# Constant matrix products into free banks: in the first FFN and ahead of the second attention's first heads

## What was changed

A helper multiplies a constant tile of ones (bf16, 128x128 weights against 512 columns) into a PSUM bank, n times; nothing reads the product. It is called in eight places of TensorE's program, and nothing else is changed.

```diff
+            def keep_busy(n, bank):
+                for _ in range(n):
+                    mm(ps[:, bank, :], onesb[:, :], onesb[:, :].unsqueeze(1).to_broadcast([P, 4, P]))
...
                 if t + 2 < CH:
                     turn_attn(t + 2)
+            keep_busy(5, 6)
             turn(1, 0, 4)
+            keep_busy(9, 6)
             turn(1, 1, 5)
+            keep_busy(11, 6)
...
             for t in (2, 3):
                 pe.wait_ge(hT_ready, CH + t - 1)
                 turn(1, t, 4 + t % 2)
+            keep_busy(5, 6)
             turn_hot(0)
...
                     pe.wait_ge(hid_ready, NG * CH)
                     turn2(0, 0)
+                    keep_busy(3, 2)
                     project_values(0)
+                    keep_busy(6, 2)
                 pe.wait_ge(hsel_ready, t + 1)
...
                     if i == CT // 2 - 1 and t + 1 < CH:
+                        if t + 2 == CH:
+                            keep_busy(5, 3)
                         turn_hot(t + 1)
...
             project(0)
+            keep_busy(4, 1)
             features(0)
             features(1)
+            keep_busy(8, 1)
             for t in range(CH + 2):
```

## The program it belongs to

```python
# layer 0 FFN: 9 paths, each token keeps the path with the best score
x_mixed = _mix(x, mix_kernel)                       # 3-tap mix along the sequence
h = jnp.einsum('bsd,pdm->bspm', x_mixed, W1) + b1
stacked_paths = jnp.einsum('bspm,pmd->bspd', h, W2) + b2
scores = jnp.tanh(x_mixed @ Wo1 + bo1) @ Wo2 + bo2
idx = jnp.argmax(scores, axis=-1)
weights = jax.nn.one_hot(idx, P, dtype=stacked_paths.dtype)
collapsed = jnp.einsum('bspd,bsp->bsd', stacked_paths, weights)
return _layernorm(x + collapsed, gamma, beta)
...
# layer 1 attention: linear attention in blocks of 32 tokens, 8 heads
qp = jax.nn.elu(jnp.einsum('bhcsd,hdf->bhcsf', q, proj)) + 1.0
kp = jax.nn.elu(jnp.einsum('bhcsd,hdf->bhcsf', k, proj)) + 1.0
kv = jnp.einsum('bhcsf,bhcsd->bhcfd', kp, v)
num = jnp.einsum('bhcsf,bhcfd->bhcsd', qp, kv)
z = 1.0 / (jnp.einsum('bhcsf,bhcf->bhcs', qp, kp.sum(axis=3)) + 1e-08)
out = num * z[..., None]
...
# the whole
h = _layernorm(x) * (1 + ca) + sa;  x = x + ga * _L0_attn_ref(h, ...)
h = _layernorm(x) * (1 + cb) + sb;  x = x + gb * _L0_ffn_ref(h, ...)
h = _layernorm(x) * (1 + ca) + sa;  x = x + ga * _L1_attn_ref(h, ...)
h = _layernorm(x) * (1 + cb) + sb;  x = x + gb * _L1_ffn_ref(h, ...)
```

## Where the time went without the edit

| what | before |
|---|---|
| time, median of 3 runs (range) | 764.12 us (763.19 to 764.22) |
| the profiled execution, its span | 764.04 us, 762.3 us |
| TensorE busy | 639.6 us (84%) |
| VectorE busy | 560.3 us (74%) |
| ScalarE busy | 453.4 us (59%) |
| TensorE's granted clock, 492 to 496 us | 0.50 |
| the same, 504 to 508 us | 0.57 |
| the same, 508 to 532 us | 1.00 |
| the same, 536 to 544 us | 0.50 |
| the same, 556 to 560 us | 0.62 |

### One profiled run, no edit

The page is one execution under the profiler, slowest core; times in us unless marked ns, Lnnn a source line. Parts: engine busy times, 40 slices in busy tenths (PEclk is TensorE's granted clock), DMA queues, the critical chain, the costliest instruction groups (busy, mean ns, idle before and its releaser), DMA issues.

```text
span 762.3 us, 17172 instructions
## 1 busy us (share of the span) xinstructions
PE 639.6 (84%) x6872; PEld 288.2 (38%) x6872; DVE 560.3 (74%) x1346; ACT 453.4 (59%) x875; POOL 154.7 (20%) x204
## 2 busy tenths in 40 slices
PE   4768999999999999999999999599867898515990
PEld 2532222333333333333332333345634555413780
DVE  6788999899888998888977661648786688631333
ACT  1612565778778777777788898233267787203430
POOL 7711010101011120011110112301121004461551
PEclk9965999999999999999999999889789999556995
DMA  4556900000610004200000000600000001003016
GB/s 131 141 154 114 214 8 1 3 1 1 110 17 2 1 1 86 40 2 1 1 2 1 2 2 2 248 1 1 0 3 3 3 3 32 20 20 73 26 32 175
DMA packets 32532, 31.99 MB, mean 42 GB/s; under 512 B 5124, under 2 KB 28812, under 8 KB 32196
## 3 DMA queue, kind: packets, MB, share of 16 engines
q1 hardware_dynamic: 29836, 27.77, 14.8%
q0 software_dynamic: 1792, 2.54, 1.1%
q10 hardware_dynamic: 824, 0.59, 0.3%
HBM read 20.64 MB, written 11.12 MB: 42 GB/s over the span
## 4 chain that ended last, share of the span: by engine, by line
PE 54%; DVE 24%; ACT 10%; SPq 5%; issue 4%; DMA 2%; POOL 2%; POOLq 0%; DVEq 0%; ACTq 0%
PE ps L1373 51%; DVE tmax L1063 12%; SPq L480 5%; ACT pT L817 4%; DVE KS L1199 3%; POOL slot_in_dram L713 1%; ACT QS L794 1%; ACT KS L897 1%; PE ps L1477 1%; ACT KS L896 1%; DVE stats L958 1%; DVE nrm L972 1%; PE ps L1470 1%; DMA KS<-picked_dram 1%; DVE mv L963 1%
## 5 line engine op out<-in xcount | busy, mean ns | idle before, releaser
L1063 DVE TENSOR_REDUCE tmax<-ps 128x1 f32<-128x512 f32 (+3 forms) x640 | 346.8, 604 | 47.5 <-PE ps L1373 43.5
L817 ACT ACTIVATE pT<-ps 128x512 f32<-128x512 f32 (+3 forms) x640 | 289.7, 547 | 103.3 <-PE ps L1373 101.5
L1373 PE MATMUL ps<-QS,KS 64*128 64x512 bf16 (+3 forms) x1280 | 161.7, 350 | 4.6 <-DVE tmax L1063 2.4
L1373 PE MATMUL ps<-pT,Vg 128*32 128x512 f32 (+3 forms) x1280 | 151.3, 546 | 2.5 <-ACT shared L802 2.0
L1373 PE MATMUL ps<-KS,QS 64*128 64x512 bf16 (+3 forms) x640 | 136.7, 366 | 14.1 <-DVE tmax L1063 6.2
L691 POOL TENSOR_SCALAR_AFFINE_SELECT pT<-pT 128x512 f32<-128x512 f32 x64 | 40.6, 635 | 373.4 <-ACT pT L817 373.3
L1373 PEld LDWEIGHTS ps<-KS,QS 64*128 64x128 bf16 x640 | 40.4, 95 | 156.7 <-DVE tmax L1063 110.8
L1373 PEld LDWEIGHTS ps<-QS,KS 64*128 64x128 bf16 x1280 | 56.3, 95 | 67.8 <-ACT pT L817 20.7
L621 POOL TENSOR_TENSOR rstd<-ve,neghalf 128x4 f32<-128x4 f32 x20 | 20.5, 1023 | 133.5 <-DVE ve L967 133.5
L1199 DVE SCALAR_TENSOR_TENSOR KS<-ps,KS 128x1024 f32<-128x1024 f32 x32 | 39.0, 1218 | 8.8 <-ACT KS L897 8.7
L896 ACT ACTIVATE KS<-ps 128x1024 f32<-128x1024 f32 x32 | 32.7, 1021 | 17.8 <-PE ps L1373 17.5
(11 more groups left out here) (205 smaller groups left out, 651.8 us busy)
## 6 DMA issues: line engine op xcount, KB each, us to landing
QS<-in_L_ffn_w_dram SPq DMA_DIRECT2D x2, 2048.0 KB, 10.4
qk_parts_dram<-shared SPq DMA_DIRECT2D x24, 128.0 KB, 2.5
KS<-qk_parts_dram SPq DMA_DIRECT2D x12, 192.0 KB
picked_dram<-zeros SPq DMA_DIRECT2D x1, 2048.0 KB, 19.4
KS<-picked_dram SPq DMA_DIRECT2D x8, 256.0 KB, 4.9
slot_in_dram<-zeros SPq DMA_DIRECT2D x1, 1320.0 KB, 14.1
QS<-qk_parts_dram SPq DMA_DIRECT2D x20, 64.0 KB
QS<-qk_parts_dram SPq DMA_DIRECT2D x6, 192.0 KB
```

The lines of the kernel that those rows point to most:

```text
L817: act.activation(pT[:, u % 3, j, off:CW], ps[:, ring_bank(('score', n)), off:CW], ACT.Exp, scale=SCALE)\
L1063: dve.tensor_reduce(tmax[:, it % 2, HG * qi + 2 * pr + o, kc:kc + 1], ps[:, ring_bank(('piece', 2 * a + o)), 0:piece_width(a)], AX.X, ALU. ...
L1373: return pe.matmul(o, lhsT, rhs, start=start, stop=stop, skip_group_check=True)
```

## Measured

New time over old: 0.9957, so close to no change.

The changed kernel takes 760.53 us (median of 10 runs, 757.87 to 763.11), the kernel before 764.06 us (10 runs, 762.84 to 764.49). The ratio is 0.9957 with a 95% interval of 0.9943 to 0.9971: 3.5 us faster, where 4.8 us was forecast (759.3 us, with 755.5 to 762.3 us as the range). Two things matter for the reading. The profiled execution of the changed kernel is the fastest of its ten (757.87 us, span 756.1 us), so the 6.2 us between the two profiles' spans overstate the gain. And its times spread over 5.2 us, those of the kernel before over 1.7 us. (The change has nine calls; the text on it above says eight places, which is a miscount.)

The account below looks back on a forecast made before the run. The prediction took TensorE, at half clock after waits for VectorE and ScalarE, to be on the chain of waits. Gains of 2.5 + 2.3 = 4.8 us, less a little, gave 759.3 us, range 755.5 to 762.3 us.

Parts of the forecast that it names:

- First half: First half of the first FFN: fillers holding TensorE's clock at 1.0 were to gain 2.5 us, net of VectorE's delay.
- faster products: First FFN, chunks 0 and 1: wo and w1s products at full clock were to gain near 2.9 us, all on the chain.
- a faster turn: The turn before the wo and w1s products of chunks 0 and 1 was to gain 0.3 us.
- the five fillers ahead of the first turn: Ahead of the first hot turn: they delay VectorE's copy of it and chunk 1's mix, priced at 0.6 us lost.
- Second half: Second half of the first FFN through the second attention's early heads: 2.3 us gained from TensorE's half-clock stretch, 535.5 to 545.4 us.
- VectorE's last selection of a path: Ahead of the output products: it ends at 541.93 us, TensorE began on it at 542.92 us, so 1.0 us to gain.
- The products at full clock: Output products behind VectorE's last selection: running them at full clock was to gain about 1.1 us more.
- The second attention's first heads: Third head's features could gain another microsecond, but VectorE is full from 556 to 573 us, so 0.2 us was counted.
- The carry: From the gained stretches to the kernel's end: 4.8 us carries, less a little for clock falls moving to other heads.
- The way to the other side: Fillers overrun waits, the clock still falls, including in heads TensorE bounds: about 766 us; slower by over 0.2% had chance 0.05.

## Looking back

### Why the prediction held in its FFN terms and was too high in its sum

**The main cause: filler work keeps TensorE's clock at its full level in the first FFN.** The added constant products (fillers) hold the granted clock at 1.00 from 492 to 544 us, where it had been 0.50 to 0.57 in three stretches, and from the first attention's first output product to the second attention's first block scores the kernel takes 69.83 instead of 74.44 us, 4.6 us less (a second profile of each gives 69.79 and 75.92 us). With the same instructions cut to 8 columns each the clock stays at 0.50 there, that stretch takes 75.4 us, and the time is 764.83 us against 763.91 us before: the work counts, not the instructions.

**First half, forecast 2.5 us.** The forecast took faster products near 2.9 us, a faster turn 0.3 us, less 0.6 us by which the five fillers ahead of the first turn of chunk 0's mask (the hot turn) delay VectorE; that makes 2.6 us, though 2.5 us was written. In the first profiles of the two kernels it was 2.31 us from chunk 0's path scores to chunk 1's hot turn and 0.32 us before them, 2.6 us together, and the chain of waits shows those five fillers on it. These steps were right, but the size was that of a mild execution of the kernel before: the first of the two stretches takes 18.1 to 19.9 us without these fillers, and with the first four filler calls alone the kernel took 3.6 us less than before in the medians (760.30 against 763.91 us).

**Second half, forecast 2.3 us.** The forecast was that VectorE's last selection of a path limits the gain ahead of the output products to 1.0 us: TensorE now waits for the end of that very selection, and the gain is 0.9 us. The products at full clock, forecast 1.1 us: 1.05 us (4.73 to 3.68 us). The second attention's first heads, forecast 0.2 us because VectorE is full: 0.2 us up to the second projection, although the clock is at half for 10 us there. All three came out as forecast. (The clock fell at 535.1 us before, not at 535.5 us as the forecast read it, which changes nothing here.)

**The carry, "4.8 us, which carries to the end, less a little": the step that failed.** The terms came in at 4.8 us in the first profiles of the two kernels, and the time fell by 3.5 us. Two things take from the gain on the way, and the forecast named only the second and priced neither.

First, the fillers' instructions cost in the second FFN's expert products, near the end of the kernel: these take 41.65 to 42.05 us in four profiles with 44 or 56 added products and 40.82 to 41.18 us in four with 30 or fewer, on average 41.9 against 41.0 us. With the added products cut to 8 columns, the loss of 1 us stays and no gain is left, so it goes with the instructions and not with their work.

Second, falls of the clock that come in some executions: "a little" was 1.6 to 1.7 us each time one met products that held the kernel up. With the five later filler calls alone one came at the second projection and 0.6 us of 2.0 us was left in the time; in a second profile of the whole change one came ahead of the last heads; and with two of the filler calls taken out, one came in the first FFN's first half, some 40 us before their place. The kernel before has such falls too: from the first block scores to the second attention's last output product it takes 103.7 and 104.2 us in its two profiles, and 102.7, 104.3, 104.7 and 105.3 us in the four profiles with later fillers of full width. The falls fit the spread of the changed kernel's ten times, 757.9 to 763.1 us: the mean granted clock was 0.933 in the two fastest and 0.918 and 0.921 in the two slowest. How often each of these falls comes was not measured, a profile shows one execution, and so how the missing 1.3 us divides between the two causes stays open.

Part of the closeness of the sum is luck. With 3.6 us for the first half and 2.0 us for the second, measured without the way to the end, about 5.6 us would be the gain, an estimate from the medians and the profiles, and about 2 us of it is lost, so the low first term hides part of what the carry missed.

**The way to the other side** (fillers that overrun, falls moved into heads that TensorE bounds, 766 us): its second part is real, as the kernel with the five later filler calls alone shows, where one such fall took 1.65 of 2.0 us, but it left the whole change faster. In the first profile of the changed kernel only the group ahead of the first hot turn overran its wait, by the 0.6 us above.

**The place.** Nearly all of the gain comes from the first four calls: with them alone the kernel takes 760.30 us, with all nine 759.81 us on the same chip. The two calls at the second attention's first heads bring nothing that can be measured: without them 760.64 us, ratio 0.995 to the kernel before, the same as with them.

### What to carry to other kernels

Where a stretch runs at half clock after short waits and TensorE is on the chain of waits behind them, filler products that fit into the waits buy the clock back; count the gain only up to the line of another engine that becomes the next limit, and test with products of a few columns whether it is the clock. Where another engine is full, as VectorE was in these heads, half clock on TensorE cost nothing and filler bought nothing. Instructions that do no useful work are not free even off the chain: look for what they move far behind their place (here 140 to 200 us), and take several profiles before a difference of 1 us is put down to a change.

### What the runs showed of the hardware

- The clock's falls are not fixed to the program. The kernel before, run twice, was at half clock around 504 to 508 and 535 to 546 us once, and around 507 to 511 and 545 to 549 us the other time; the same first four filler calls kept 1.00 through the first FFN's first half in three profiles and lost it at 504 us in a fourth, where none of TensorE's waits in the 14 us before the fall was longer than 0.8 us. The Trainium skill, page "TensorE: Matmul & The Clock Gate", Part 1 (The HAM clock gate), says that the monitor's window runs freely and does not start with the kernel, so that the same program meets the switch at other places. The two profiles of the kernel before agree with that.
- A fall's price depends on who bounds: 10 us at half clock in the first heads of the changed kernel left the stretch from the first block scores to the third projection at 42.88 us (43.07 us before), while a fall at 573.7 us, with the five later filler calls alone, cost 1.65 us.
- Added instructions cost where they do not stand. With 56 products of 8 columns (0.5 us for eleven) the second FFN's expert products took 1 us more, 140 to 200 us behind the place of the added ones; the kernel's time was 0.9 us higher in the median, with an interval for the ratio (0.9999 to 1.0017) that just includes no difference.
